# Pieces of small tables asked for earlier, W1 split in earlier turns, and the first quad's last groups collected as one batch

### Which function is being tuned?

```python
e = jnp.stack([tbl_0[ids[:, 0]], ..., tbl_38[ids[:, 38]]], axis=1)   # (2048, 39, 64)
s = jnp.sum(e, axis=-1)
z = s[:, _ROW] * s[:, _COL]                     # 741 pairs
h = jnp.concatenate([z, dense_ctx], axis=1)
h = jnp.maximum(h @ W_top1 + b_top1, 0.0)       # 757 -> 512
h = jnp.maximum(h @ W_top2 + b_top2, 0.0)       # 512 -> 256
y = h @ W_top3
```

### What was edited?

- SyncE asks for pieces 1, 2 and 3 right behind the first one's companions, ahead of its wait for `low_written`; it asked for piece 1 only. The later pieces are asked for two places further ahead than before.
- The low digits' spreads of groups 0 and 1 are issued by ScalarE's queue in turn 2; the others stay on SyncE's.
- ScalarE makes the high halves of W1 in turns 24 to 29 (28 to 33 before), and VectorE all six low halves in turns 26 to 31 (two in turns 30 and 31 before, four behind the turns).
- The kept rows of the last three groups for the first quad are collected in one batch after turn `FIRST_DONE` instead of one batch for each, in another bank (`zt_ps[0]`), in a group of 32 partitions for each. ScalarE copies that bank to `looked_T` and then the first 32 partitions of `looked_ps` over its first ones; `turn_first` adds the four parts by matmuls with `fold` in place of transposes.

```diff
--- before.py
+++ after.py
@@ -60,6 +60,9 @@
 ROWS_PER_PIECE = 32
 PIECE_SLOTS = 6
 
+PIECES_FIRST = 4
+SPREADS_FIRST = 2
+
 
 ON_TENSOR = tuple(range(1, 9))
 STREAM = tuple(range(9))
@@ -246,6 +249,8 @@
         sel_banks = [sel_ps, h1_ps[0], h1_ps[1]]
         back_first = zt_ps[1][:, 0:QT * LANES].rearrange("p (k f) -> p k f", f=LANES)
         back_rest = looked_ps[:, 0:QT * AHEAD * LANES].rearrange("p (k h f) -> p k h f", k=QT, f=LANES)
+
+        first_rest_ps = zt_ps[0]
         back_ps = looked_ps[:, 0:QT * LANES].rearrange("p (k f) -> p k f", f=LANES)
 
         def slot_of(columns, t):
@@ -349,9 +354,9 @@
         batches = {}
         for q in range(NQ):
             numbers = [n for n, (of, _) in enumerate(turns) if of == q]
-            parts = [numbers] if q < LAST else [numbers[:1], numbers[1:]]
-            for part in parts:
-                batches[part[-1]] = part
+            part = numbers if q < LAST else numbers[1:]
+            batches[part[-1]] = part
+        batches[FIRST_DONE] = [FIRST_DONE - 2, FIRST_DONE - 1, FIRST_DONE]
 
 
         with_units = sorted(STEP_UNITS)
@@ -368,8 +373,8 @@
 
             return sum(gathered_columns(of) for of in range(g % 2, g + 1, 2))
 
-        W1_HIGH_TURN = 28
-        W1_TURNS = range(30, 32)
+        W1_HIGH_TURN = 24
+        W1_TURNS = range(26, 32)
         W1_HALF = K1 // 2
         COEF_FIRST = 2
 
@@ -389,6 +394,10 @@
             slot = strip_slot(strip)
             before = sum(n % PIECE_SLOTS == slot for n in range(NQ))
             return 16 * (before + strips.index(strip) // PIECE_SLOTS + 1)
+
+        def spread_of(q):
+
+            return low_dram[START[q]:START[q] + WIDTH[q], :].unsqueeze(0).broadcast_to((SMALL_LOW, WIDTH[q], T * P))
 
         block = ctx.enter_context(nc.Block())
 
@@ -426,15 +435,14 @@
             sp.dma_start(high_ids, ids_T[LOOK:NG, :].rearrange("f (c b) -> (f c) b", b=QB)).then_inc(
                 high_ids_in, 16)
             sp.dma_start(coef_raw[0:KF_ROWS, COEF_FIRST * P:], coef[:, COEF_FIRST * P:]).then_inc(coef_in[1], 16)
-            load_piece(1)
+            for n in range(1, PIECES_FIRST):
+                load_piece(n)
 
             sp.wait_ge(low_written, 16)
-            for q in range(NQ):
-                sp.dma_start(low_spread[0:unit_rows(q), q, :],
-                             low_dram[START[q]:START[q] + WIDTH[q], :].unsqueeze(0).broadcast_to(
-                                 (SMALL_LOW, WIDTH[q], T * P))).then_inc(low_in[q], 16)
-                if 1 <= q and q + 1 < NQ:
-                    load_piece(q + 1)
+            for q in range(SPREADS_FIRST, NQ):
+                sp.dma_start(low_spread[0:unit_rows(q), q, :], spread_of(q)).then_inc(low_in[q], 16)
+                if PIECES_FIRST <= q + 2 < NQ:
+                    load_piece(q + 2)
             sp.wait_ge(high_digits_made, 2)
             sp.dma_start(high_dram.rearrange("f (c b) -> (f c) b", b=QB), high_digits[:, :]).then_inc(
                 high_written, 16)
@@ -770,10 +778,7 @@
                 keep(n, sel_banks[n % SEL_RING])
             zt_low(0, "first", 0)
             zt_low(0, "first", 1)
-            w1_low(len(W1_TURNS))
             zt_low(0, "first", 2)
-            for c in range(len(W1_TURNS) + 1, K1):
-                w1_low(c)
             dve.wait_ge(w2_hi_made, 1)
             nc.vector.tensor_tensor(w2_lo[:, :, :], w2_raw, w2_hi[:, :, :].bitcast(f32),
                                     ALU.subtract).then_inc(w2_split, 1)
@@ -789,10 +794,10 @@
                     act.wait_ge(sel_done, n - HOT_RING + 1)
                 nc.scalar.activation(onehot[:, n % HOT_RING, :], bank_[:, :], ACT.Relu).then_inc(onehot_made, 1)
 
-            def copy_looked(first, last, count):
+            def copy_looked(first, last, count, from_=looked_ps):
 
                 act.wait_ge(collected, count)
-                nc.scalar.activation(looked_T[first:last, :], looked_ps[first:last, :], ACT.Copy).then_inc(
+                nc.scalar.activation(looked_T[first:last, :], from_[first:last, :], ACT.Copy).then_inc(
                     looked_copied, 1)
 
             def place_looked(h, source, lane, column, count, turned):
@@ -924,9 +929,14 @@
                 one_hot(n, a_banks[n % A_RING])
                 if n == 2:
                     coefs(COEF_FIRST, NU)
+                    act.wait_ge(low_written, 16)
+                    for q in range(SPREADS_FIRST):
+                        nc.scalar.dma_start(low_spread[0:unit_rows(q), q, :], spread_of(q)).then_inc(low_in[q], 16)
                 if 0 <= n - W1_HIGH_TURN < K1:
                     w1_high(n - W1_HIGH_TURN)
                 if n == FIRST_DONE + 4:
+                    copy_looked(0, P, FIRST_DONE + 1, first_rest_ps)
+                    act.wait_ge(looked_copied, 1)
                     copy_looked(0, LANES, FIRST_DONE + 1)
                 if n == PLACE_TURN:
                     place_looked(0, back_first, 0, NG, F, 1)
@@ -987,27 +997,36 @@
                                                ident[:, :])
                 last.then_inc(sums_turned, 1)
 
-            def collect(n, group, first, last):
+            def collect(n, group, first, last, to=looked_ps):
 
                 u, _ = units[n]
                 start = WINDOW[WIDTH[u] if u < NQ else 1] + ONE_AT - unit_lane(u)
                 count = unit_rows(u)
-                nc.tensor.matmul(looked_ps[group * LANES:(group + 1) * LANES, :],
+                nc.tensor.matmul(to[group * LANES:(group + 1) * LANES, :],
                                  const_sb[0:count, start:start + LANES], kept[0:count, n % KEPT_RING, :],
                                  start=first, stop=last).then_inc(collected, 1)
 
+            def collect_turn(n):
+                q, h = turns[n]
+                if h == 0 and q >= LAST:
+                    if q == LAST:
+                        pe.wait_ge(sums_copied, len(ON_TENSOR))
+                    collect(n, 1 + q - LAST, True, True, first_rest_ps)
+                else:
+                    collect(n, h, q == 0, q == (LAST - 1 if h == 0 else NQ - 1))
+
             def turn_first():
 
-                pe.wait_ge(looked_copied, 1)
+                pe.wait_ge(looked_copied, 2)
                 for k in range(QT):
-                    last = nc.tensor.transpose(back_first[:, k, :], looked_T[0:LANES, k * P:(k + 1) * P],
-                                               ident[0:LANES, 0:LANES])
+                    last = nc.tensor.matmul(back_first[:, k, :], looked_T[:, k * P:(k + 1) * P], fold,
+                                            start=True, stop=True)
                 last.then_inc(back_done, 1)
 
             def turn_rest():
 
                 lanes = LANES * AHEAD
-                pe.wait_ge(looked_copied, 2)
+                pe.wait_ge(looked_copied, 3)
                 for k in range(QT):
                     last = nc.tensor.transpose(looked_ps[:, k * lanes:(k + 1) * lanes],
                                                looked_T[0:lanes, k * P:(k + 1) * P], ident[0:lanes, 0:lanes])
@@ -1016,7 +1035,7 @@
             def turn_back(g):
 
                 lanes = LANES * min(len(STEP_UNITS[g]), QT)
-                pe.wait_ge(looked_copied, 3 + with_units.index(g))
+                pe.wait_ge(looked_copied, 4 + with_units.index(g))
                 for k in range(QT):
                     last = nc.tensor.matmul(back_ps[:, k, :], looked_T[0:lanes, k * P:(k + 1) * P],
                                             fold[0:lanes, :], start=True, stop=True)
@@ -1244,14 +1263,14 @@
                 if n - 2 in batches:
                     pe.wait_ge(kept_made, n - 1)
                     for m in batches[n - 2]:
-                        collect(m, turns[m][1], turns[m][0] == 0, turns[m][0] == NQ - 1)
+                        collect_turn(m)
             pe.wait_ge(onehot_made, len(turns))
             transpose_z(0, 0, 2, "first")
             pe.wait_ge(kept_made, len(turns))
             for last in range(len(turns) - 2, len(turns)):
                 if last in batches:
                     for m in batches[last]:
-                        collect(m, turns[m][1], turns[m][0] == 0, turns[m][0] == NQ - 1)
+                        collect_turn(m)
             pe.wait_ge(w1_split, W1_HALF)
             head(0)
             turn_rest()
```

### What did one profiled run look like?

How to read it: one execution, slowest core, us unless ns; L and a number is a source line. 1 busy time by engine, 2 the same in 40 slices (tenths; PEclk the granted TensorE clock), 3 DMA queues, 4 the chain that set the end, 5 groups by cost and what they waited for, 6 DMA issues and landing times.

```text
span 203.4 us, 3433 instructions
## 1 busy us (share of the span) xinstructions
PE 181.4 (89%) x1238; PEld 141.7 (70%) x1238; DVE 123.5 (61%) x203; ACT 97.0 (48%) x348; POOL 134.9 (66%) x144
## 2 busy tenths in 40 slices
PE   0859899999999757999799999989969999999993
PEld 0733254444425337999799879989857999999882
DVE  2275557774648977568968965878567146046225
ACT  3554255444469361757748745946414314123330
POOL 3777777777777877877877777777778777720000
PEclk9999999999999997999999999999999999999999
DMA  5968999999991147912963961711111111100000
GB/s 157 307 217 276 342 338 391 387 335 349 263 367 49 26 119 246 331 35 60 407 246 85 411 218 29 234 25 26 29 26 19 29 26 26 29 13 0 0 3 2
DMA packets 12358, 32.94 MB, mean 162 GB/s; under 512 B 3374, under 2 KB 4758, under 8 KB 11190
## 3 DMA queue, kind: packets, MB, share of 16 engines
q1 hardware_dynamic: 7846, 28.20, 40.1%
q0 software_dynamic: 4352, 4.47, 9.7%
q10 hardware_dynamic: 144, 0.07, 0.1%
HBM read 32.64 MB, written 0.08 MB: 161 GB/s over the span
## 4 chain that ended last, share of the span: by engine, by line
POOL 53%; PE 22%; issue 17%; DMA 3%; DVE 3%; ACT 0%; DVEq 0%
POOL rows L482 53%; PE h_ps L1054 12%; PE h_ps L1087 4%; DMA ids_sb<-in_ids 2%; PE zt_ps L1030 1%; DMA rows<-in_tbl,ids_sb 1%; PE h_ps L1190 1%; PE zt_ps L1087 1%; DVE z L639 1%; DVE kept L602 1%; PE sel_ps L1087 1%; PE sel_ps L1054 1%; PE looked_ps L995 0%; PE looked_ps L1104 0%; PE zt_ps L1044 0%
## 5 line engine op out<-in xcount | busy, mean ns | idle before, releaser
L482 POOL DMA_INDIRECT rows<-in_tbl,ids_sb x136 | 134.1, 986 | 43.7 <-issue 41.1
L1054 PE MATMUL h_ps<-zt_hi,w_hi 128*128 128x256 f32 x168 | 48.0, 286 | 3.0 <-DVE w_lo L743 3.0
L1054 PE MATMUL h_ps<-zt_lo,w_hi 128*128 128x256 f32 x168 | 47.5, 283 | 0.0
L1054 PE MATMUL h_ps<-zt_hi,w_lo 128*128 128x256 f32 x168 | 47.4, 282 | 0.0
L1054 PEld LDWEIGHTS h_ps<-zt_hi,w_hi 128*128 128x128 f32 x168 | 32.3, 192 | 4.5 <-DVE w_lo L743 4.1
L1054 PEld LDWEIGHTS h_ps<-zt_lo,w_hi 128*128 128x128 f32 x168 | 32.4, 193 | 0.3
L1054 PEld LDWEIGHTS h_ps<-zt_hi,w_lo 128*128 128x128 f32 x168 | 32.2, 192 | 0.0
L602 DVE SCALAR_TENSOR_TENSOR kept<-low_spread,const_sb,h_ps 96x512 f32<-96x512 uint8 (+1 forms) x24 | 17.7, 743 | 10.8 <-PE h_ps L964 10.8
L834 ACT ACTIVATE piece<-piece 128x64 f32<-128x64 f32 x100 | 24.0, 245 | 0.0
L662 DVE SCALAR_TENSOR_TENSOR h_lo<-h_ps,h_hi 128x512 fp32r<-128x512 f32 x14 | 9.6, 688 | 21.5 <-ACT h_hi L856 21.5
L790 ACT ACTIVATE onehot<-a_ps 128x512 fp32r<-128x512 f32 x24 | 14.3, 594 | 14.6 <-PE a_ps L955 14.1
(11 more groups left out here) (125 smaller groups left out, 295.9 us busy)
## 6 DMA issues: line engine op xcount, KB each, us to landing
piece<-in_small SPq DMA_DIRECT2D x9, 1024.0 KB, 14.2
piece<-in_stream SPq DMA_DIRECT2D x8, 800.0 KB, 8.0
piece<-in_stream SPq DMA_DIRECT2D x8, 768.0 KB, 7.1
rows<-in_tbl,ids_sb POOLq DMA_INDIRECT x136, 2.4
piece<-in_w SPq DMA_DIRECT2D x2, 768.0 KB, 18.5
low_spread<-low_dram SPq DMA_DIRECT2D x6, 192.0 KB, 6.2
low_spread<-low_dram SPq DMA_DIRECT2D x3, 256.0 KB, 17.9
piece<-in_w SPq DMA_DIRECT2D x1, 512.0 KB
```

Of the source, the lines that this page charges most:

```text
L482: nc.gpsimd.indirect_dma_start(out=rows[:, slot, t, f * D:(f + 1) * D], out_offset=None, in_=tables[f], in_offset=bass.IndirectOffsetOnAxi ...
L1054: last = nc.tensor.matmul(out_ap, lhs[a][:, k, m * P:(m + 1) * P], rhs[b][:, k * NB:(k + 1) * NB], start=(k == 0 and (a, b) == terms[0]), ...
```

### How fast was the old version?

| | |
|---|---|
| time, median of 3 runs | 206.38 us (206.19 to 206.89) |
| the profiled execution's own time | 205.23 us, span 203.4 us |
| PE (TensorE matmul) busy | 181.4 us, 89% |
| POOL (GpSimd) busy | 134.9 us, 66% |
| DVE (VectorE) busy | 123.5 us, 61% |
| ACT (ScalarE) busy | 97.0 us, 48% |
| chain that ended last | POOL 53%, PE 22%, issue 17% |
| gathers (L482) | 136, mean 986 ns |

### Faster or slower?

The edit cost 0.56% of the run time.

| | before | after |
|---|---|---|
| time, median of 20 runs each | 205.91 us (204.64 to 207.41) | 207.03 us (205.66 to 208.28) |
| the profiled execution's own time | 205.23 us, span 203.4 us | 207.20 us, span 205.4 us |
| ratio after / before | | 1.0056, 95% interval 1.0032 to 1.0081 |

The change made the kernel slower, by 0.56%. The kernel before measured 206.38 us in its first three runs and 205.91 us over 20. The two medians are 1.12 us apart; the two profiled executions, from which all traces come, are 1.97 us apart, so what is added up from the traces explains a larger difference than that of the medians.

A forecast was written before the change was run, and what follows sets the result against it. It took GpSimd's chain of indirect gathers, unbroken until 146.71 us, to set the end; 3 to 6 us gained earlier would become waiting before z of step 5, summing to 0: 206.3 us, no change, range 205.2 to 207.9 us.

The forecast's parts named there:

- The steps may begin 3 to 6 us sooner: Before the steps: splitting W1 sooner, earlier pieces and one batch of collects together let the steps begin 3 to 6 us sooner.
- the spreads share the DMA engines with three pieces: In front of the steps: named as standing against the gain, beside one more copy on ScalarE; no size given.
- The sum on the path that sets the end is 0: On the path through GpSimd's gathers: the change touches none of them, so the end moves by 0; within 0.3% had 0.48.
- the time gained becomes waiting in front of z of step 5: Where TensorE transposes z of step 5, at 153.19 us: the 3 to 6 us gained earlier turn into waiting there.
- the shift of some tenths: In GpSimd's gathers: a shift of some tenths of a us remains where VectorE's work falls beside them.
- The low halves of W1, 3.0 us: TensorE's wait of 3.0 us for the low halves of W1: splitting W1 sooner removes most of it.
- The 2.5 us for the first table: TensorE's wait of 2.5 us for the first table of a piece: earlier pieces remove part of it.
- perhaps 2 us: Before the steps: one batch of collects instead of three spares perhaps 2 us, an estimate.
- The strongest way to slower: At z of step 5: TensorE idles almost 5 of 12 us, lower clock costs 1.1 us or more, 207.6 us; slower 0.25.

### Why was the prediction wrong?

The measured outcome is 0.56% slower (1.0056, interval 1.0032 to 1.0081). Its main cause: pieces 2 and 3, 1 MB each, are now asked for beside pieces 0 and 1, ahead of the low digits' round trip through DRAM. They hold the first spread back, so that the first keep (VectorE's first instruction of the look-up turns that needs the spread low digits) starts at 24.30 us instead of 17.69. The part on the DMA queues alone, without the rest of the change, made the kernel 2.65% slower (211.62 us, ratio 1.0265). The rest alone, the sooner split of W1 and the one batch, left it where it was (0.9979, interval 0.9944 to 1.0014). Within the part on the DMA queues it is the starts of the first keep that tell the pieces from the move of two spreads to ScalarE's queue; the total times of the kernels that undo one of the two do not (ratios 1.0014 and 1.0017, intervals of 0.4% to either side).

Three terms are used below. The front is what comes before the first layer. The output product is the small matmul with W3 that ends a step on TensorE. The gate is the place where TensorE's transposes of z of step 5 wait for what GpSimd gathers.

**"The steps may begin 3 to 6 us sooner": this is the step that failed.** The first layer began 6.32 us later (79.75 against 73.43 us). The prediction named that the spreads share the DMA engines with three pieces, and put that at nothing without a reason. The kernel before shows how to find a price: the spread was issued at 14.68 us and the keep that needs it started at 17.69 us, after VectorE had been idle for 3.48 us waiting for it. So the round trip set the first keep, and what was put into the DMA engines ahead of it would delay it. An estimate from the rate of 394 GB/s below: two more pieces of 1024 KB are 2.1 MB and take 5.3 us. The keep was 6.61 us late, 5.51 us of it between the issue of the spread and the keep. The two timelines, first before, then after:

```profile
14.68 1.28 SPq L433 DMA_DIRECT2D low_spread<-low_dram  x2
...
17.69 0.74 DVE L602 SCALAR_TENSOR_TENSOR kept<-low_spread,const_sb,sel_ps 96x512 f32<-96x512 uint8 x1 [3.48 <-DMA low_spread<-low_dram]
```

```profile
15.78 1.55 ACTq L934 DMA_DIRECT2D low_spread<-low_dram  x2
...
24.30 0.74 DVE L610 SCALAR_TENSOR_TENSOR kept<-low_spread,const_sb,sel_ps 96x512 f32<-96x512 uint8 x1 [9.53 <-DMA low_spread<-low_dram]
```

From issue to keep it was 3.01 us and is now 8.52 us; the write of the digits ahead of it ends 1.1 us later. The windows from 14 to 18 us, before and then after (the last three figures are the granted clock, the DMA engines' share and GB/s):

```profile
14.00:18.00 4.00, 4.00 (x15) 1.39 (x14) 0.53 (x2) 0.76 (x2) 2.83 (x3) 1.00 0.52 134
```

```profile
14.00:18.00 4.00, 4.00 (x13) 1.27 (x13) 0.74 (x2) 0.68 (x2) 2.85 (x4) 0.50 1.02 394
```

Before, the engines stood half idle when the spread came (share 0.52, 134 GB/s); after, they were full (1.02, 394 GB/s). The Trainium skill says in "DMA: Bandwidth & Descriptors", section "Queues, rings and completion order", that SyncE and ScalarE own separate rings but on the same 16 DMA engines, and that an engine takes turns between the rings packet by packet. The runs agree that the engines are shared: on ScalarE's queue with no piece asked for beside it the spread let the keep start at 18.39 us, with piece 2 beside it at 21.76 us, and on SyncE's queue with pieces 2 and 3 ahead at 24.57 us. That a ring of its own helps the spread past the pieces, as taking turns might let one hope, they do not show: from issue to keep it was 8.52 us on ScalarE's queue and 8.43 us on SyncE's.

**"The sum on the path that sets the end is 0, and the time gained becomes waiting in front of z of step 5": the sum is right for a front that comes sooner, wrong for one that comes later; the place of the waiting is wrong.** With W1 and the batch alone the output product of step 0 came 4.40 us sooner, within the 3 to 6 us of the prediction, and TensorE still transposed z of step 5 at 153.28 us (153.19 before). But the gained time was gone before that: ahead of step 3 VectorE stood idle for 3.17 us until a gather had landed, TensorE waited 3.2 us for z, and a low clock came behind it. In front of z of step 5 TensorE was idle for 0.62 us, less than the 1.92 us before. The gathers hold a sooner front at more than one step. In the other direction the gate has little slack. From the output product of step 3 to that of step 4 it was 21.08 us before, and 18.99 us in each of the three kernels that came late (the changed one, the DMA part alone, VectorE held up), so 2.09 us is all that a late front got back in these three traces. It got back less where the gathers ran later: with the pieces ahead and all spreads on SyncE's queue the last gather of step 5 was issued 1.07 us later than before, and of 2.56 us at step 3 the kernel got back 0.94. The changed kernel was 3.71 us late at step 3, less 2.09 makes 1.62 us at step 4, and its profiled span was 2.0 us longer (the medians are 1.12 us apart). The gathers were not what was late: the last one of step 5 was issued at 146.69 us, 0.02 us sooner than before, so the shift of some tenths that the prediction left room for did not come either. That traffic as such is not needed for the loss was shown by the kernel before with VectorE kept busy ahead of the first keep: its span grew from 203.4 to 210.2 us after a delay of 8.41 us.

**The low halves of W1, 3.0 us: right.** The wait is gone. W1 and the batch together are worth more beside a late front than alone: the DMA part with them costs 0.56%, without them 2.65%, where the two alone bring nothing that was measured. At the output product of step 0 the changed kernel is 4.20 us ahead of the DMA part alone (95.61 against 99.81 us). The changed kernel got back 2.46 of the 6.32 us between the start of the first layer and the output product of step 0: some 2.2 us of the old wait lay there, and the low clock there (0.91 from 72 to 90 us before, 1.00 after) went too, while a new wait of 1.3 us for `zt_lo` (the low half of the transposed z) came.

**The 2.5 us for the first table, "part of it": wrong.** It became 3.0 us: VectorE began the first piece's sum at 10.48 us instead of 10.11, when the piece had landed, and the table followed at 13.38 us instead of 13.00. With W1 and the batch alone, the pieces asked for as before, the wait was 3.1 us, so the half microsecond can't be put down to the pieces.

**The batch, "perhaps 2 us": not settled.** From the first keep to the first transposes of z it was 50.32 us before and 49.04 us with W1 and the batch alone, 1.3 us less; but the granted clock from 10 to 36 us was 1.00 in the one trace and 0.87 in the other, and no run has the batch by itself.

**The strongest way to slower, TensorE sooner at the gate, a longer wait there and a lower clock behind it: not the cause here.** After the change TensorE was busy for 11.96 of the 12 us ahead of the transposes and the clock was full. It was seen elsewhere: with the change but the pieces asked for as before TensorE waited there, the clock was 0.68 from 150 to 154 us, and the transposes came at 154.43 us, 1.24 us later than before, with the last gather only 0.33 us later. With W1 and the batch alone it struck ahead of step 3 (a wait of 3.2 us, then a clock of 0.50 from 116 to 120 us). The Trainium skill says in "TensorE: Matmul & The Clock Gate", Part 1, that the clock has two levels, 1.2 and 2.4 GHz, and that activity is what lifts the throttle; the traces agree, 0.50 being the lower level. The time forecast for this way, 207.6 us, lies near the measured 207.03 us, but by another route.

**What stays open.** With the pieces ahead and the spreads on SyncE's queue the kernel took 1.0017 of the time before, interval 0.9979 to 1.0054, though its first keep was as late. Up to step 3 it lost less than the changed kernel, with a granted clock of 0.87 instead of 0.67 from 10 to 36 us. That clock is not set by the DMA part alone: it was 1.00 in the trace of the kernel before, but 0.87 with W1 and the batch alone, where the first keep came at 18.07 us. Nor is the trace of the kernel before a usual one: its mean clock over the span was 0.992, where 23 executions of the same kernel in a later round had a median of 0.975. How much of the 0.56% is due to the clock in front, and whether the queue of the two spreads has a part in it, was not settled; the 2.65% of the DMA part alone stands clear of both.

### What carries over to other kernels?

Before asking for big loads earlier, look for a small transfer that something waits for: when an engine sits idle in front of a landing (here 3.48 us), what is put in flight ahead of it delays the start of everything behind it (here 6.6 us for two more pieces of 1 MB), on whichever of the two queues tried the small one went. Slack at a gate is to be measured in both directions: here a front 4.4 us sooner brought nothing, and one that was late got back 2.1 us and paid the rest. A wait that is cut short in one place and comes back in front of the gate can cost more than its length: behind one of 3.2 us the granted clock was 0.50 for four microseconds.

### What did the runs show of the hardware?

- What is in flight when a transfer is issued delays its landing: the same first spread let its keep start 3.01 us behind its issue before the change and 8.52 us behind it after, with the DMA engines' share at 0.52 and 1.02 from 14 to 18 us.
- A wait of TensorE of 3.2 us was followed by four microseconds at a granted clock of 0.50. A lead of 4.53 us at step 1 became a lag of 1.44 us at step 2, more than the wait itself.
- The gathers' own pace is not quite fixed: the last one of step 5 is issued at 146.71, 146.79, 147.04, 147.57 and 147.78 us in five kernels whose gathers are the same and whose chains run through it. With W1 and the batch alone one gather of 1.51 us instead of 0.94 stands beside VectorE's pairs `z` (it began at 114.47 us, and z ran from 114.23 to 116.00 us).
